# Casts of found positions and four slot matrices moved from VectorE to ScalarE

### What does this kernel compute?

```python
def blk_fn(xx):
    t = jnp.max(xx[:, None, :] + Wt[None, :, :], axis=-1) + bt
    z = t[:, :, None]
    cvx = jnp.max(z * sl_cvx[None] + of_cvx[None], axis=-1)
    ccv = jnp.min(z * sl_ccv[None] + of_ccv[None], axis=-1)
    return s * cvx + (1.0 - s) * ccv
trop = jax.lax.map(blk_fn, xb).reshape(T, FFN)
classical = jax.nn.gelu(xf @ Wc + bc, approximate=False)
g = jax.nn.sigmoid(xf @ Wg + bg)
fused = g * trop + (1.0 - g) * classical
out = fused @ Wd + bd
```

### Which lines change?

The cast of the found positions to bf16 (`hand_index`) is taken off DVE and issued on ACT as a copy, at eight places of ACT's list; the index tile becomes six, and DVE signals `index_found` after the drain that closes `locate8`. The four slot matrices, on DVE four comparisons of 128x128, become on ACT four absolute differences of 128x128 and, after a wait for them, one relu over 128x512. They stand behind the first three of the six hinge lines that open an iteration on ACT. DVE's parts of a selection go from four to three.

```diff
@@ -1112,7 +1112,8 @@
         TO = carve(NH)
         YE = [carve(G4 * YW).rearrange("p (j w) -> p j w", j=G4) for _ in range(2)]
         YO = carve(YW)
-        slotm = [carve(P) for _ in range(G4)]
+        slotm_all = carve(G4 * P)
+        slotm = [slotm_all[:, j * P:(j + 1) * P] for j in range(G4)]
         slotT = carve(G4 * P)
         xna, xT4 = [m1_f[:, (G4 + i) * GW:(G4 + i + 1) * GW] for i in range(3)], carve(GW)
         OHD = carve(8 * P // 2).bitcast(BF16)
@@ -1127,7 +1128,7 @@
         rest = [carve(8 * G4) for _ in range(2)]
         resto = carve(8 * NG)
         taken = carve(2 * NG)
-        index = carve(8).bitcast(U32)
+        index = [carve(8).bitcast(U32) for _ in range(ROUNDS)]
         idxb = [carve(4).bitcast(BF16) for _ in range(ROUNDS)]
         padded = carve(4).bitcast(BF16)
         opened = padded[:, G4 - 1:2 * G4 - 1]
@@ -1161,6 +1162,7 @@
         out_summed, out_made, out_stored = sem("out_summed"), sem("out_made"), sem("out_stored")
         ones_made, index_ready, oh_turned, oh_differed, oht_ready = (
             sem("ones_made"), sem("index_ready"), sem("oh_turned"), sem("oh_differed"), sem("oht_ready"))
+        index_found, slot_differed = sem("index_found"), sem("slot_differed")
         cand_summed, cand_used, first_ready = sem("cand_summed"), sem("cand_used"), sem("first_ready")
         min_ready, open_ready, slotm_ready = sem("min_ready"), sem("open_ready"), sem("slotm_ready")
         bm_filled, bm_read = sem("bm_filled"), sem("bm_read")
@@ -1430,6 +1432,26 @@
                     act.wait_ge(oh_differed, q + 1)
                     act.activation(OHT[q % 2], OHD, ACT.Relu, bias=ones[:, 0:1], scale=-1.0).then_inc(oht_ready, 1)
 
+                def slot_matrices(h):
+
+                    act.wait_ge(bm_read, h * FILLS + F_SLOT + 1)
+                    wait(act, bm_filled, (h - 1) * FILLS + F_SLOTT + 1)
+                    for j in range(G4):
+                        act.activation(slotm[j], coli[:, :], ACT.Abs, bias=PMALL[:, h * G4 + j:h * G4 + j + 1],
+                                       scale=-1.0).then_inc(slot_differed, 1)
+                    act.wait_ge(slot_differed, h * G4 + G4)
+                    act.activation(slotm_all, slotm_all, ACT.Relu, bias=ones[:, 0:1], scale=-1.0).then_inc(slotm_ready, G4)
+
+                def hand_index(b):
+
+                    if b not in NUMBER:
+                        return
+                    n = HANDED[b]
+                    act.wait_ge(index_found, n + 1)
+                    if n >= ROUNDS:
+                        act.wait_ge(oh_turned, NUMBER[HAND[n - ROUNDS]] + 1)
+                    act.copy(idxb[n % ROUNDS], index[n % ROUNDS]).then_inc(index_ready, 1)
+
                 def first(b):
 
                     if b not in NUMBER:
@@ -1494,7 +1516,10 @@
                     onehots(("T", g, 1))
                     if g >= 2:
                         act.wait_ge(z_ready, (g - 1) * G4)
-                    lines(0, 0, ENTRIES)
+                    lines(0, 0, 3)
+                    if slots:
+                        slot_matrices(g - 1)
+                    lines(0, 3, ENTRIES)
                     if g >= 1:
                         normalised(g + 1)
                     gate_of(0)
@@ -1507,9 +1532,15 @@
                     if slots:
                         act.wait_ge(bm_filled, (g - 1) * FILLS + F_SLOTT + 1)
                         act.copy(slotT, BM[:, :]).then_inc(bm_read, 1)
-                    lines(1, 0, 4)
+                    lines(1, 0, 2)
+                    if g >= 1:
+                        hand_index(("T", g, 3))
+                    if slots:
+                        hand_index(("S", g - 1, 0))
+                    lines(1, 2, 4)
                     if slots:
                         onehots(("S", g - 1, 0))
+                        hand_index(("S", g - 1, 1))
                     else:
                         onehots(("T", g, 2))
                     lines(1, 4, ENTRIES)
@@ -1525,6 +1556,7 @@
                     else:
                         onehots(("T", g, 3))
                     lines(2, 3, ENTRIES)
+                    hand_index(("T", g + 1, 0))
                     gate_of(2)
                     gelu_of(2)
                     if slots:
@@ -1532,9 +1564,11 @@
                     lines(3, 0, 3)
                     first(("T", g, 3))
                     onehots(("T", g + 1, 0))
+                    hand_index(("T", g + 1, 1))
                     lines(3, 3, ENTRIES)
                     gate_of(3)
                     gelu_of(3)
+                    hand_index(("T", g + 1, 2))
                     if slots:
                         act.wait_ge(bm_filled, (g - 1) * FILLS + F_XT + 1)
                         wait(act, fn_summed[0], (g - 1) * NC)
@@ -1552,6 +1586,8 @@
                 act.wait_ge(ones_made, 5)
                 normalised(0)
                 normalised(1)
+                for j in range(G4):
+                    hand_index(("T", 0, j))
                 onehots(("T", 0, 0))
                 first(("T", 0, 0))
                 for g in range(NG + 2):
@@ -1565,21 +1601,17 @@
                     dve.drain()
                     dve.max(dst, src)
 
-                def locate8(src, dst):
-
+                def locate8(src, dst, b):
+
+                    n = HANDED[b]
+                    wait(dve, index_ready, n - ROUNDS + 1)
                     dve.drain()
-                    dve.max_index(index, dst, src)
+                    dve.max_index(index[n % ROUNDS], dst, src)
                     dve.match_replace(src, dst, src, FAR)
                     dve.drain()
-
-                def hand_index(b):
-
-                    n = HANDED[b]
-                    if n >= ROUNDS:
-                        dve.wait_ge(oh_turned, NUMBER[HAND[n - ROUNDS]] + 1)
-                    dve.tensor_copy(idxb[n % ROUNDS], index).then_inc(index_ready, 1)
-
-                SELECT_PARTS = 4
+                    dve.sem_inc(index_found, 1)
+
+                SELECT_PARTS = 3
 
                 def select(g, j, part):
 
@@ -1590,10 +1622,8 @@
                         dve.wait_ge(y_made, g + 1)
                         find8(y, top[g % 2][j])
                     elif part == 1:
-                        locate8(y, top[g % 2][j])
+                        locate8(y, top[g % 2][j], ("T", g, j))
                     elif part == 2:
-                        hand_index(("T", g, j))
-                    else:
                         dve.max(rest[g % 2][:, 8 * j:8 * j + 8], y)
 
                 def maximum(b, k):
@@ -1643,17 +1673,12 @@
                     dve.scalar_tensor_tensor(PMALL[:, h * G4:(h + 1) * G4], BM[:, 0:G4], 1.0, opened, ALU.add,
                                              ALU.mult).then_inc(bm_read, 1)
                     dve.tensor_scalar(closed, opened, 1.0, -FAR, ALU.subtract, ALU.mult)
-                    dve.wait_ge(bm_read, h * FILLS + F_SLOT + 1)
-                    for j in range(G4):
-                        dve.tensor_scalar(slotm[j], coli[:, :], PMALL[:, h * G4 + j:h * G4 + j + 1], None,
-                                          ALU.is_equal).then_inc(slotm_ready, 1)
 
                 def slot_candidates(h, r):
                     if r == 0:
                         dve.wait_ge(bm_read, h * FILLS + F_ROWS + 1)
                     find8(YO[:, 0:P], topo[:, 8 * r:8 * r + 8])
-                    locate8(YO[:, 0:P], topo[:, 8 * r:8 * r + 8])
-                    hand_index(("S", h, r))
+                    locate8(YO[:, 0:P], topo[:, 8 * r:8 * r + 8], ("S", h, r))
                     if r == 1:
                         dve.max(resto[:, 8 * h:8 * h + 8], YO[:, 0:P])
```

### Where does the old version spend its time?

One profiled execution on the slowest core, in us unless ns is written; L12 is line 12 of the kernel. 1 busy time (PEld: TensorE's weight loads), 2 busy tenths in 40 slices (PEclk: granted clock), 3 DMA queues, 4 the chain that ended last, 5 costly groups with the idle time before them and its releaser, 6 DMA issues. The chain is left out here.

```text
span 1711.8 us, 23845 instructions
## 1 busy us (share of the span) xinstructions
PE 1423.7 (83%) x6987; PEld 797.2 (47%) x7073; DVE 1310.5 (77%) x2954; ACT 965.5 (56%) x1454; POOL 400.0 (23%) x316
## 2 busy tenths in 40 slices
PE   1594699999998877888898888888888888888874
PEld 1473466666665653344444344344444444444442
DVE  4588644444444477989999999999989999999865
ACT  1471223233332644486686686686686686686675
POOL 2000000000000110023423333333333333433355
PEclk9796799999999898999999999999999999999986
DMA  6110000000000000000000000000000000000000
GB/s 177 34 52 13 0 1 0 0 0 0 0 0 0 1 1 1 1 1 1 7 7 1 7 7 1 7 7 1 7 7 1 7 7 1 7 7 1 7 7 14
DMA packets 27419, 17.11 MB, mean 10 GB/s; under 512 B 3242, under 2 KB 25018, under 8 KB 27322
## 3 DMA queue, kind: packets, MB, share of 16 engines
q1 hardware_dynamic: 25210, 11.75, 2.5%
q10 hardware_dynamic: 2112, 4.19, 0.9%
HBM read 11.74 MB, written 4.19 MB: 9 GB/s over the span
## 5 line engine op out<-in xcount | busy, mean ns | idle before, releaser
L1288 PE MATMUL ps<-WP,work 128*128 128x512 bf16 x2218 | 565.3, 384 | 85.0 <-DVE work L1611 23.8
L1288 PEld LDWEIGHTS ps<-WP,work 128*128 128x128 bf16 x2304 | 207.3, 98 | 377.9 <-DVE work L1611 71.9
L819 ACT ACTIVATE work<-ps,c,sc 128x512 f32<-128x512 f32 x128 | 99.6, 778 | 246.4 <-PE ps L775 246.3
L844 DVE SCALAR_TENSOR_TENSOR work<-ps,nc,WB 128x512 f32<-128x512 f32 x128 | 95.8, 750 | 154.7 <-PE ps L780 151.9
L1611 DVE SCALAR_TENSOR_TENSOR work<-ps,work 128x512 f32<-128x512 f32 x240 | 178.3, 743 | 19.4 <-PE ps L1288 9.0
L1611 DVE SCALAR_TENSOR_TENSOR EX<-ps,work,EX 128x512 f32<-128x512 f32 x224 | 167.0, 745 | 29.9 <-PE ps L1288 15.3
L1611 DVE SCALAR_TENSOR_TENSOR M<-ps,work,M 128x512 f32<-128x512 f32 x224 | 166.9, 745 | 21.6 <-PE ps L1288 11.5
L1234 POOL TENSOR_TENSOR work<-work 128x512 f32<-128x512 f32 x64 | 83.0, 1296 | 378.7 <-DVE work L1624 378.7
L1429 ACT ACTIVATE work<-ps,work 128x1024 bf16<-128x1024 bf16 x96 | 106.9, 1114 | 99.6 <-PE ps L1268 99.6
L787 PEld LDWEIGHTS ps<-Wo,work 128*128 128x128 f32 x1024 | 132.9, 191 | 60.8 <-issue 45.9
L1227 POOL TENSOR_TENSOR work<-EX 128x512 f32<-128x512 f32 x64 | 83.2, 1301 | 260.7 <-ACT EX L1472 260.4
(11 more groups left out here) (298 smaller groups left out, 2229.1 us busy)
## 6 DMA issues: line engine op xcount, KB each, us to landing
work<-in_adj_dram SPq DMA_DIRECT2D x16, 256.0 KB, 2.8
out_dram<-work SPq DMA_DIRECT2D x16, 256.0 KB, 2.3
W<-in_L_ffn_W_dram SPq DMA_DIRECT2D x2, 512.0 KB
Wo<-in_L_ffn_Wo_dram SPq DMA_DIRECT2D x1, 512.0 KB
WtS<-in_L_ffn_Wt_dram SPq DMA_DIRECT2D x1, 256.0 KB
Wc<-in_L_ffn_Wc_dram SPq DMA_DIRECT2D x1, 256.0 KB
Wg<-in_L_ffn_Wg_dram SPq DMA_DIRECT2D x1, 256.0 KB
Wd<-in_L_ffn_Wd_dram SPq DMA_DIRECT2D x1, 256.0 KB
```

The costliest lines, as they stand in the source:

```text
L819: act.activation(h1[e % 2], PS[1 + e % 2][:, :], ACT.Relu, bias=c1[:, e:e + 1], scale=sc1[:, e:e + 1]).then_inc(h1_ready, 1)
L844: dve.scalar_tensor_tensor(h2[e % 2].rearrange("p (t n) -> p t n", n=P), PS[3 + e % 2][:, :].rearrange("p (t n) -> p t n", n=P), nc2[:, e: ...
L1288: last = pe.matmul(PS[u % CB4][:, :], OHT[q % 2][:, k * P:(k + 1) * P], WP[:, part, :], start=(part == 0), stop=(part == 2))
```

### What were the times without the change?

| what | value |
|---|---|
| time, median of 3 runs | 1712.75 us |
| profiled execution, its own time | 1713.59 us |
| its span in the profile | 1711.8 us |
| busy over the span: PE, DVE, ACT, POOL | 83%, 77%, 56%, 23% |
| busy between 770 and 1700 us, of 930 us: PE, DVE, ACT, POOL | 792.4, 836.1, 665.0, 348.0 us |

### Faster or slower?

Change in run time: +2.0%.

The changed kernel takes 1746.92 us (median of 4 runs, 1744.91 to 1748.04) against 1712.16 us of the kernel before (4 runs). The ratio is 1.0201, with a 95% interval of 1.0188 to 1.0214: 2% slower, where 1725 us had been forecast. The profiled execution took 1746.88 us and its span is 1745.0 us, 33.2 us more than the span before.

A forecast was written before the change was run, and what follows sets the result against it. ACT's list was taken as the path from the merges to T1's second candidate, DVE behind it. About 1.1 us more per iteration, 16 us over 15: 1712.75 + 16 - 4 = about 1725 us, 8 in 10 between 1706 and 1740.

The forecast's parts named there:

- DVE's saving in that stretch: On DVE between the merges and T1's second candidate: the 1.9 us saved only lengthens DVE's idle time.
- The price of the matrices: In ACT's list between the merges and T1's second candidate: differences plus relu cost 2.2 us, all delaying `first`.
- The four differences that make the matrices: In ACT's list ahead of `first`: four 128x128 differences, priced by the four normalisations, cost 1.6 us at most.
- What the casts give back: Behind T1's second candidate, where DVE is the path: five casts leave DVE, 1.2 us, part lost, 1.1 us gained.
- The first iterations and the tail: Prologue and first iterations, where ACT has no hinge lines: give back some 4 us.

### Why the direction was right and the size wrong

**The main cause.** The kernel became 34.8 us slower (1746.92 against 1712.16 us) because the four slot matrices were put into ACT's list where DVE waits for ACT. T1 is the second batch of eight candidates of an iteration. From its one-hots, which follow the copies of the merged results, ACT works without a gap up to `first`, which writes T1's first candidate; DVE's second candidate of T1 needs it. The matrices take 1.99 us of ACT there, and the stretch from the end of the merges to that second candidate grew from 11.96 to 13.94 us in nearly every iteration. With the matrices alone on ACT the kernel took 1743.54 us, with the casts alone 1712.34 us, against 1711.68 us before.

**DVE's saving in that stretch is worth nothing.** The forecast said that the 1.9 us of comparisons taken from DVE would only lengthen its idle time, as ACT's list sets this stretch. This step was right. DVE's idle time at T1's second candidate went from 1.44 to 4.82 us. DVE was on the whole the fullest engine (836 of 930 us busy in the last layer), and yet its load did not set the time of this candidate. With four normalisations moved from this stretch of ACT's list into its idle gaps between those copies, and nothing else touched, the kernel before fell from 1711.68 to 1693.63 us.

The Trainium skill, in Perfetto Trace Analysis, section Identifying the Most-Contended Engine, takes the engine with the highest occupancy and says "Optimize this engine first". These runs don't bear that out for one repeated stretch: DVE had the highest occupancy of DVE, ACT and POOL, 16.1 us less work on it (1294.4 against 1310.5 us, the casts alone moved) gave no time, 40.9 us less (casts and matrices) came with 34.8 us more time, and moving 1.5 us per iteration within the less occupied ACT gave 18.05 us. The same page's section Optimizing Scalar/DVE Operations says that handing work to ScalarE may make sense where DVE is saturated; here the casts, moved outside the stretch in which ACT was the path, shortened an iteration by 0.26 us and the kernel not at all (1712.34 against 1711.68 us), and the matrices, moved into it, cost 31.9 us.

**The price of the matrices.** The forecast was 2.2 us per iteration; the trace shows 1.98. The four differences that make the matrices were priced like four normalisations of the same shape, 1.6 us, and took 1.26, so this term was slightly too large.

**What the casts give back.** The forecast had the rest of the iteration give back 1.1 us, because five casts of 0.25 us leave DVE there. This term was mis-sized, and it is the step that failed within the iterations. The 14 iterations behind the first one grew by 25.0 us together, 1.8 each, of which 2.0 lie in the stretch, so the rest gave back only 0.2 us. Even this is not the casts' doing: with the matrices alone on ACT and the casts still on DVE the same 14 took 912.2 us, with both on ACT 912.0, so beside the matrices the casts gave 0.2 us in all 14. Without the matrices they gave 0.26 us per iteration. With the casts alone on ACT, laid over one iteration of before, DVE gained 0.3 us at one cast and a few hundredths to 0.2 us at the others, and lost parts of it again at waits of 0.2 to 0.5 us for the next candidate. Where the casts stand on ACT, S0's second candidate waits 0.25 us for ACT, which it did not before. The 0.9 us between 1.1 forecast and 0.2 measured is more than all that an iteration adds beyond the forecast (1.8 against 1.1 us), as the matrices cost 0.2 us less than forecast.

**The first iterations and the tail.** The forecast had the start of the layer give back 4 us, on the ground that ACT has no hinge lines there and so has room. This step failed outright: the start and the tail, for which nothing had been forecast, cost 8.2 us together. ACT's list now holds the four casts of the first group ahead of the first one-hots, so these wait for the fourth position where before they waited only for the first. The end of the first merges came 3.3 us later with the casts alone and 2.4 us later in the changed kernel. Counted from the layer's first normalisation (at 641.05 us before, 641.16 with the casts alone, 640.26 in the changed kernel) it is 3.2 and 3.1 us, as the layers ahead happened to be 0.8 us shorter in the changed kernel's profile. In the iteration after that, ACT is indeed idle, but idle because it waits for the slots, and then needs 2 us for what DVE had ready in 0.87. These are ACT, DVE and PE in the changed kernel's timeline at that place:

```profile
691.02 0.15 DVE L1673 SCALAR_TENSOR_TENSOR PMALL<-ps,work 128x4 f32<-128x4 f32 x1
...
691.21 1.28 ACT L1440 ACTIVATE work<-coli,PMALL 128x128 f32<-128x128 f32 x4 [2.49 <-DVE PMALL L1673]
692.58 0.72 ACT L1443 ACTIVATE work<-work,ones 128x512 f32<-128x512 f32 x1
...
693.45 2.07 PE L1311 MATMUL ps<-work 128*128 128x130 f32 x8 [2.24 <-ACT work L1443]
...
696.89 2.46 DVE L1641 SCALAR_TENSOR_TENSOR M<-ps,work,M 128x512 f32<-128x512 f32 x3 [3.36 <-PE ps L1290]
```

PE waits 2.24 us for the matrices, and ACT's own `first`, behind them in the list, is late as well (it ends at 695.41). DVE's next candidate comes from the matmuls that PE does behind those of the matrices, and DVE waits 3.36 us for it. This iteration is 2.8 us longer, and 2.6 us longer with the matrices alone.

The last group's part and the tail add 3.0 us, of which 2.8 came with the matrices alone and 1.0 with the casts alone. There, too, the matrices hold up ACT's list: behind them ACT copies the packed rows in which DVE searches next. The search starts 6.68 us behind the end of the last merges in the kernel before (first row) and 8.65 us behind it in the changed kernel (second row):

```profile
1626.07 0.29 DVE L1566 MAX8 work<-work 128x8 f32<-128x128 f32 x1 [0.32 <-ACT work L1505]
1658.28 0.29 DVE L1602 MAX8 work<-work 128x8 f32<-128x128 f32 x1 [1.50 <-ACT work L1530]
```

These are 2.0 of the 3.0 us; where the last 1.0 us arises was not followed.

**The sum.** Forecast: +16 for the iterations and -4 for the start, +12, which is 1725 us. Measured, in the spans: +25.0 and +8.2, +33.2. Of the 21 us between them, 9 lie in the iterations and 12 at the ends.

### What carries over to other kernels?

Before work is moved to the emptier engine, look up the place in that engine's own list: what stands behind it there, who waits for that, and whether the list runs without a gap up to it. A wait that bears another engine's name may be this engine's, so compare the start with the end of every instruction it needs. And work taken from the fullest engine is worth only what is left after its next wait, at the start of a pipeline as well as in the middle.

### What did the runs show of the hardware?

Four 128x128 comparisons on DVE took 1.90 us where a POOL addition ran beside them, and 0.87 us in the first iteration, where POOL was idle. Beside the addition three of them took 0.28 or 0.29 us, and the fourth, which started just behind the addition's start, 1.30 us. The kernel before, once each:

```profile
688.82 0.87 DVE L1648 TENSOR_SCALAR work<-coli,PMALL 128x128 f32<-128x128 f32 x4
...
1248.01 1.90 DVE L1648 TENSOR_SCALAR work<-coli,PMALL 128x128 f32<-128x128 f32 x4
1248.55 1.27 POOL L1227 TENSOR_TENSOR work<-EX 128x512 f32<-128x512 f32 x1 [3.57 <-ACT EX L1472]
1249.83 0.74 DVE L1611 SCALAR_TENSOR_TENSOR EX<-ps,work,EX 128x512 f32<-128x512 f32 x1
```

POOL's addition ends at 1249.82 and DVE's next instruction starts at 1249.83. A DVE step with two inputs from SBUF (a SCALAR_TENSOR_TENSOR of the changed kernel with the normalisations moved) did the same, 1.47 us beside a POOL addition and 0.74 us behind one. The Trainium skill, SBUF — State Buffer, section SBUF: two separate sides, tells of a port pair that DVE and GpSimd (POOL) share: where DVE's instruction is in a two-port mode, or has two inputs in SBUF while GpSimd reads SBUF, the one that starts first holds the pair for the whole instruction and the other stands still. These rows agree, with 1.0 us lost on four comparisons and 0.73 us on one step.

ACT made four differences of 128x128 in 1.26 us, one start every 0.3 us, and a cast of 128x8 in 0.19 us on average. The differences took as long in an iteration where POOL added beside them as in the first one, where POOL was idle (1.26 and 1.28 us).
